# Causal mask of two heads in four: a VectorE add into PSUM in place of a TensorE matmul

## The chip, the cores and the metric

The kernel runs on one core of a Trainium2 chip. The metric is device time in microseconds (us), median of three runs. The core has five engines with queues of their own: TensorE (PE in the profile, its weight loads PEld), VectorE (DVE), ScalarE (ACT), GpSimd (POOL) and SyncE (SP, which here issues only DMAs). They meet by semaphores alone. The program is written by hand, engine by engine: each engine's order is fixed.

## The reference, cut to what matters

The layer is `x + attn(norm(x)) * silu(ffn(norm(x)))` for 4 sequences of 1024 tokens, width 512; the feed-forward part is a mixture of 8 experts, two for each token. The change lies in the attention part, which has 16 query heads in 4 groups of 4, and one key and value head for each group:

```python
q = (x @ Wq).reshape(B, S, N_HEADS, HEAD_DIM).transpose(0, 2, 1, 3)
k = (x @ Wk).reshape(B, S, N_KV_HEADS, HEAD_DIM).transpose(0, 2, 1, 3)
v = (x @ Wv).reshape(B, S, N_KV_HEADS, HEAD_DIM).transpose(0, 2, 1, 3)
q = q * cos + _rotate_half(q) * sin
k = k * cos + _rotate_half(k) * sin
scores = jnp.einsum('bhqd,bhkd->bhqk', q, k) / scale
causal = jnp.tril(jnp.ones((S, S), dtype=bool))
scores = jnp.where(causal[None, None], scores, -jnp.inf)
attn = jax.nn.softmax(scores, axis=-1)
out = jnp.einsum('bhqk,bhkd->bhqd', attn, v)
return out.transpose(0, 2, 1, 3).reshape(B, S, N_HEADS * HEAD_DIM) @ Wo
```

## The kernel before

Three stages run one after the other: `stage_route` (to some 158 us), `stage_experts` (to some 2125 us) and `stage_attention` (from 2130 us to the end). Only the last is touched.

**Rounds and steps.** The attention stage goes through 16 rounds, one for each sequence (batch) and group of heads, and a round through 8 steps i = 0 to 7. Step i takes the 128 queries of tile i and the keys of tiles 0 to i, so its scores are (i + 1) * 128 columns wide. Nearly every product is made of three matmuls of split numbers (high * high, low * high, high * low), to come near f32. `rounds` (L1048) writes a body of the steps 3, 4, 5, 6, 7 and then 0, 1, 2 of the next round. For each of the first three batches a loop of three such bodies (back edge at L1062) is followed by one body with the work of the batch's end in it (gather L1197, mix L1560 and L1562, silu L1441, gate L1570 to L1574; back edge of the loop over batches L1061). Then a loop of three bodies for the last batch (L1065) and a last round written out.

**What PE does in a step.** It turns the probabilities of step i (`turn`, L1298), projects the next tile's queries (`q_part`, L1234) and its key and value (`kv`, L1249), makes the scores of the heads 2 and 3 (`scores`, L1284), multiplies turned probabilities by values (`use`, L1310) and the result by Wo (`wo_part`, L1327), turns the next queries and keys (`turn_qk`, L1260 and L1265), and makes the scores of the heads 0 and 1 of the next step last. `slot_plan` (L903) spreads the pieces between the turns by a list of costs; it does not know of masks.

**The mask.** The last columns of a row of scores, the tile in which keys and queries are the same 128, need the causal mask. The three matmuls leave their PSUM group open there, and a fourth one, a mask of 0 and a large negative number turned through an identity, adds it (L1287): one 128-column matmul with a weight load of its own for each head and step, so 32 a round and 512 in all.

**What follows a row of scores.** DVE takes the row's maximum from PSUM (`maximum`, L1513), ACT the exponential with its sum (`exp`, L1407), DVE the reciprocal for two heads at once (L1518), POOL scales the probabilities (L1162), and only then can PE turn them. The scores have two PSUM tiles, `a_ps0` for the heads 0 and 2 and `a_ps1` for 1 and 3: PE writes head h + 2 when the exponential of head h is done.

**The other work on the same engines.** Each projection goes through DVE as well: two multiplies for the rotation (`rope`, L1489 and L1493), then two adds on POOL (L1169 for the queries, L1172 for the key). The turned queries and keys are split by ACT (`keep_qk`, L1402) and DVE (L1535: `a_qtl`, then `a_ktl`), the turned probabilities by ACT (L1417) and DVE (L1525: `a_ptl`), and the result by ACT (L1423) and DVE (L1540: `a_otl`). In step 6 the weights of the next round are split (`split_qkv`: ACT L1430 `a_wh`, DVE L1549 `a_wl`), in step 2 those of Wo (ACT L1437, DVE L1554 `a_wol`). DVE's queue in a step has the maximum of head 2 behind the rotation of the queries, that of head 3 after it, and those of the heads 0 and 1 at the end.

**Waits that matter below.** `scores` for head 0 waits for the count of `a_ktl` splits (`qk_lo`, L1272), so a new step's scores stand behind DVE's L1535. `wo_part` of head 0 waits for the rotations (`q_roped`, `k_roped`), since its PSUM tile `a_pm` is the one that the projections used.

Of the kernel before, what the change touches and what calls it, by code (L numbers as in the profile page):

```python
# [23 lines left out]
ALU = mybir.AluOpType  # L24
# [3 lines left out]
P = 128  # L28
# [910 lines left out]
def stage_attention(nc, x, wq, wk, wv, wo, tables, out, sc, early):  # L939
# [15 lines left out]
    with ExitStack() as ctx:  # L955
        def sb(name, shape, dt=F32):
            return ctx.enter_context(nc.sbuf_tensor(name, shape, dt))

        def sem(name):
            return ctx.enter_context(nc.semaphore(name))  # L960

        def bank(name, n=512):
            return ctx.enter_context(nc.psum_tensor(name, [P, n], F32))
# [3 lines left out]
        mask = sb("a_mask", [P, P])  # L967
# [34 lines left out]
        p_s = [bank(f"a_ps{n}", 1024) for n in range(2)]  # L1002
# [13 lines left out]
        q_roped, k_roped, q_added, k_added = sem("a_q_roped"), sem("a_k_roped"), sem("a_q_added"), sem("a_k_added")  # L1016
        v_hi, v_split = sem("a_v_hi"), sem("a_v_split")
        qk_turned, qk_hi, qk_lo = sem("a_qk_turned"), sem("a_qk_hi"), sem("a_qk_lo")
        scored, maxed, exped = sem("a_scored"), sem("a_maxed"), sem("a_exped")
        inverted, normed = sem("a_inverted"), sem("a_normed")  # L1020
        p_turned, p_hi, p_lo, p_used = sem("a_p_turned"), sem("a_p_hi"), sem("a_p_lo"), sem("a_p_used")
        o_hi, o_lo = sem("a_o_hi"), sem("a_o_lo")
# [6 lines left out]
        block = ctx.enter_context(nc.Block())  # L1029

        def count(it, i):

            return STEPS * it + i
# [7 lines left out]
        def begun(it, i, n=1):  # L1041

            return not isinstance(it, int) or count(it, i) >= n
# [180 lines left out]
        def _(pe):  # L1224
# [42 lines left out]
            def scores(it, i, h):  # L1267

                t4 = 4 * count(it, i)
                if h == 0:  # L1270
                    pe.wait_ge(qk_lo, 2 * count(it, i) + 2)
                if i == STEPS // 2 and h == 1:  # L1272
                    pe.wait_ge(v_kept, count(it, i))
                    pe.wait_ge(k_roped, count(it, i))
                dst = p_s[h % 2]
                if h >= 2 or begun(it, i):
                    pe.wait_ge(exped, t4 + h - 1)
                width = (i + 1) * P
                for a in range(0, width, 512):
                    b = min(a + 512, width)  # L1280
                    diagonal = b == width
                    parts = ((qth, kth), (qth, ktl), (qtl, kth))
                    for n, (q, k) in enumerate(parts):
                        last = nc.tensor.matmul(dst[:, a:b], q[:, h, :], k[:, a:b],  # L1284
                                                start=(n == 0), stop=(n == 2 and not diagonal))
                    if diagonal:
                        last = nc.tensor.matmul(dst[:, b - P:b], ident_r[:, :], mask_r[:, :], start=False, stop=True)  # L1287
                last.then_inc(scored, 1)

# [42 lines left out]
            def step(it, i, val=True, cur=True, nx=True, wo=True, c=None):  # L1332
# [8 lines left out]
                for k, names in enumerate(plan):  # L1341
                    for d in range(DC):
                        if f"q{d}" in names:
                            q_part(nit, ni, d, m_free)
                    if "kv" in names and KV_ASIDE[ni]:
                        kv(nit, ni)
                    if "s2" in names:
                        scores(it, i, 2)
                    if "kv" in names and not KV_ASIDE[ni]:
                        kv(nit, ni)  # L1350
                    if "s3" in names:
                        scores(it, i, 3)
                    for h in range(2):
                        if f"w{h}" in names:
                            wo_part(wit, wi, h, nx, ni)
                    if k < tiles - 1:
                        use(pit, pi, k)
                    if k + 2 < tiles:
                        turn(pit, pi, k + 2)
# [8 lines left out]
                if nx:  # L1368
                    scores(nit, ni, 0)
                    scores(nit, ni, 1)  # L1370
# [114 lines left out]
        def _(dve):  # L1485
# [24 lines left out]

            def maximum(it, i, h):
                dve.wait_ge(scored, 4 * count(it, i) + h + 1)
                nc.vector.tensor_reduce(nmax[i % 2][:, h:h + 1], p_s[h % 2][:, 0:(i + 1) * P], AX_X, ALU.max,  # L1513
                                        negate=True).then_inc(maxed, 1)

# [60 lines left out]
            def step(it, i, val=True, cur=True, nx=True, wo=True, c=None):  # L1576
# [13 lines left out]
                for k, names in enumerate(plan):  # L1590
                    if f"q{DC - 1}" in names:
                        rope_q(nit, ni)
                    if "kv" in names and KV_ASIDE[ni]:
                        rope_k(nit, ni)
                    if "s2" in names:
                        maximum(it, i, 2)
                    if "kv" in names and not KV_ASIDE[ni]:
                        rope_k(nit, ni)
                    if "s3" in names:
                        maximum(it, i, 3)  # L1600
                    if k + 2 < tiles:
                        keep_p(pit, pi, k + 2)
                    for d in range(DC):
                        if split[d] == k and nx_round(it):
                            split_qkv(it + 1, d)
# [10 lines left out]
                if nx:  # L1616
                    maximum(nit, ni, 0)
                    maximum(nit, ni, 1)
# [15 lines left out]
def build(nc, x, wq, wk, wv, wo, gate_w, w1, w2, w3, tables, out):  # L1634
    with ExitStack() as ctx:
        sc = Scratch(nc, ctx)
        stage_route(nc, x, gate_w, sc)
        early = Early(nc, ctx)
        stage_experts(nc, w1, w2, w3, wq, wk, wv, tables, sc, early)
        stage_attention(nc, x, wq, wk, wv, wo, tables, out, sc, early)  # L1640
# [26 lines left out]
```

## Time and profile before

| | us |
|---|---|
| median of three runs | 4406.39 (4405.1 to 4410.22) |
| profiled execution, its own time | 4415.04 |
| its span | 4412.8 |
| of the span: attention stage | about 2270 |
| PE busy, whole span | 4178.2 (95%) |
| DVE busy | 2436.8 (55%) |
| ACT busy | 1885.0 (43%) |
| POOL busy | 938.5 (21%) |

The profile is of one execution. Its engines' busy times are sums over instructions; a matmul's end is modelled, and successive ones overlap, so what a matmul costs is the distance from its start to the next one's start and not its duration. In a timeline row, the figure in square brackets is how long the engine stood still before the instruction and what released it; "issue" there means that nothing in the profile was waited for. PEclk is the clock that TensorE was granted, as a share of 2.4 GHz.

### The profile page before, as it was taken

What the parts mean: (1) busy time and instruction counts of PE and PEld (TensorE: products, weight loads), DVE (VectorE), ACT (ScalarE), POOL (GpSimd) and SP (SyncE); (2) the same over time, 40 slices, a digit from 0 to 9 for tenths busy, and PEclk for the clock granted to TensorE, in tenths of its full rate; (3) what the DMA queues carried; (4) which work ended last, traced back from release to release, by engine and by line L of the source; (5) the groups of instructions that cost most, each with busy time, mean ns of one, the idle gap of its engine ahead of it and who ended that gap; (6) DMA issues with size and microseconds to landing.
All of it is one profiled execution on the core that took longest, in us unless ns stands there. A gap on an engine that the chain in (4) does not pass through costs nothing.

```text
span 4412.8 us, 65129 instructions
## 1 busy us (share of the span) xinstructions
PE 4178.2 (95%) x21938; PEld 3599.2 (82%) x21938; DVE 2436.8 (55%) x4352; ACT 1885.0 (43%) x3872; POOL 938.5 (21%) x1315
## 2 busy tenths in 40 slices
PE   5699999999999999999899998999989999899997
PEld 4588888888889999999788887888878888787885
DVE  6544444434344444444566666666666666666566
ACT  2333333333334444434344455444554444544444
POOL 5200000000000000000232343333433333323333
PEclk8799999999999999999999999999999999999999
DMA  7653333333334444444300022000130002200002
GB/s 255 203 172 117 116 110 115 116 112 114 109 105 155 137 144 140 152 145 140 89 25 10 24 67 87 11 24 24 55 99 11 24 14 65 82 27 25 16 21 66
DMA packets 302638, 388.31 MB, mean 88 GB/s; under 512 B 14096, under 2 KB 205584, under 8 KB 302480
## 3 DMA queue, kind: packets, MB, share of 16 engines
q1 hardware_dynamic: 282080, 331.02, 23.5%
q0 software_dynamic: 11520, 37.76, 3.0%
q10 hardware_dynamic: 8880, 17.56, 1.0%
q8 instruction: 82, 1.34, 0.1%
q14 instruction: 76, 0.62, 0.0%
HBM read 327.76 MB, written 58.53 MB: 88 GB/s over the span
## 4 chain that ended last, share of the span: by engine, by line
PE 41%; issue 4%; DVE 3%; ACT 2%; DMA 1%; POOL 0%; DVEq 0%; ACTq 0%; POOLq 0%; SPq 0%
PE a_ps L1284 9%; PE a_po L1310 8%; PE a_pm L1234 7%; PE a_pm L1327 6%; PE a_ppt L1298 5%; PE a_pm L1249 3%; PE a_ps L1249 1%; PE a_ppt L1260 1%; PE a_ps L1287 1%; ACT a_wh L1430 1%; DVE a_nmax L1513 1%; DMA a_yg<-expert_out,a_idx 1%; DVE a_wl L1549 0%; ACT a_prob L1407 0%; DVE a_ptl L1525 0%
## 5 line engine op out<-in xcount | busy, mean ns | idle before, releaser
L767 PE MATMUL e_up<-e_xth,e_up_hi 128*128 128x512 f32 (+1 forms) x2128 | 775.1, 364 | 4.6 <-DVE e_xtl L856 4.6
L767 PE MATMUL e_up<-e_xtl,e_up_hi 128*128 128x512 f32 (+1 forms) x2128 | 775.0, 364 | 0.0
L767 PE MATMUL e_up<-e_xth,e_up_lo 128*128 128x512 f32 (+1 forms) x2128 | 774.3, 364 | 0.0
L863 DVE TENSOR_TENSOR e_h<-e_up,e_gate 128x512 f32<-128x512 f32 (+1 forms) x266 | 167.1, 628 | 1085.3 <-ACT e_gate L815 1085.3
L815 ACT ACTIVATE e_gate<-e_up 128x512 f32<-128x512 f32 (+1 forms) x266 | 145.7, 548 | 1150.3 <-PE e_up L767 1150.3
L1162 POOL TENSOR_SCALAR a_prob<-a_prob,a_recip 128x896 f32<-128x896 f32 (+7 forms) x512 | 395.7, 785 | 972.9 <-DVE a_recip L1518 972.0
L1525 DVE TENSOR_TENSOR a_ptl<-a_ppt,a_pth 128x512 fp32r<-128x512 f32 x576 | 386.2, 686 | 330.2 <-ACT a_pth L1417 330.2
L1417 ACT ACTIVATE a_pth<-a_ppt 128x512 fp32r<-128x512 f32 x576 | 331.1, 596 | 530.8 <-PE a_ppt L1298 530.8
L1407 ACT ACTIVATE a_prob<-a_ps,a_nmax 128x896 f32<-128x896 f32 (+7 forms) x512 | 379.2, 742 | 294.6 <-DVE a_nmax L1513 294.5
L767 PEld LDWEIGHTS e_up<-e_xth,e_up_hi 128*128 128x128 f32 x2128 | 400.1, 188 | 54.0 <-issue 5.0
L767 PEld LDWEIGHTS e_up<-e_xth,e_up_lo 128*128 128x128 f32 x2128 | 400.0, 188 | 48.4
L767 PEld LDWEIGHTS e_up<-e_xtl,e_up_hi 128*128 128x128 f32 x2128 | 399.8, 188 | 43.8
L1513 DVE TENSOR_REDUCE a_nmax<-a_ps 128x1 f32<-128x896 f32 (+7 forms) x512 | 375.5, 751 | 43.2 <-PE a_ps L1287 37.0
L730 POOL COPY e_idx<-slots 128x4 int32 x20 | 4.0, 201 | 1786.0 <-PE e_up L754 1785.2
L779 PE MATMUL e_py<-e_down_hi,e_hth 128*128 128x512 f32 x938 | 367.9, 392 | 1.1
L779 PE MATMUL e_py<-e_down_hi,e_htl 128*128 128x512 f32 x938 | 367.7, 392 | 0.0
L779 PE MATMUL e_py<-e_down_lo,e_hth 128*128 128x512 f32 x938 | 367.1, 391 | 0.0
L1298 PE MATMUL a_ppt<-a_ident,a_prob 128*128 128x128 f32 x2304 | 331.1, 275 | 16.8 <-issue 15.1
L849 DVE TENSOR_TENSOR e_up_lo<-e_raw,e_up_hi 128x512 fp32r<-128x512 f32 x540 | 336.7, 685 | 11.6 <-ACT e_up_hi L801 11.4
L1284 PE MATMUL a_ps<-a_kth,a_qth 128*128 128x512 f32 (+3 forms) x768 | 282.8, 368 | 47.1 <-DVE a_ktl L1535 46.9
L1298 PEld LDWEIGHTS a_ppt<-a_ident,a_prob 128*128 128x128 f32 x2304 | 272.0, 141 | 65.2 <-issue 16.2
L801 ACT ACTIVATE e_up_hi<-e_raw 128x512 fp32r<-128x512 f32 x540 | 295.0, 622 | 17.4 <-DMA e_raw<-in_L_ffn_w 17.4
(245 smaller groups left out, 8520.7 us busy)
## 6 DMA issues: line engine op xcount, KB each, us to landing
e_raw<-in_L_ffn_w SPq DMA_DIRECT2D x405, 512.0 KB, 3.8
a_raw<-in_L_attn_Wq SPq DMA_DIRECT2D x16, 1024.0 KB, 5.2
a_raw<-in_L_attn_Wo SPq DMA_DIRECT2D x16, 1024.0 KB, 5.4
expert_out<-e_yo ACTq DMA_DIRECT2D x10, 1024.0 KB, 6.1
r_xin<-in_L_attn_x SPq DMA_DIRECT2D x8, 1024.0 KB, 7.6
xn_rows<-r_xn SPq DMA_DIRECT2D x8, 1024.0 KB, 5.1
xt_hi<-r_xth SPq DMA_DIRECT2D x8, 1024.0 KB, 12.8
xt_lo<-r_xtl SPq DMA_DIRECT2D x8, 1024.0 KB, 13.2
```

What stands on the lines that cost most here:

```text
L767: last = nc.tensor.matmul(p_up[m % 2][k][:, 0:n], ws[:, m % ROOM, k, d, :], xs[:, d, 0:n], start=(i == 0), stop=(i == 3 * DC - 1))
L779: last = nc.tensor.matmul(p_y[b][:, :], hs[m % 2][:, b * P:(b + 1) * P], ws[:, m % ROOM, :], start=(m == 0 and i == 0), stop=(m == MT - 1 ...
L849: nc.vector.tensor_tensor(place(up_lo, down_lo, k, m), halves(k, n), place(up_hi, down_hi, k, m).bitcast(F32), ALU.subtract).then_inc(lo_d ...
L1162: nc.gpsimd.tensor_scalar(a, a, recip[i % 2][:, h:h + 1], 1.0, ALU.mult, ALU.mult).then_inc(normed, 1)
L1234: last = nc.tensor.matmul(p_m[:, :], a[:, d, t], w[:, d, 0:GROUP * HD], start=(d == 0 and n == 0), stop=(d == DC - 1 and n == 2))
L1284: last = nc.tensor.matmul(dst[:, a:b], q[:, h, :], k[:, a:b], start=(n == 0), stop=(n == 2 and not diagonal))
L1298: last = nc.tensor.transpose(p_pt[r % 2][:, h * P:(h + 1) * P], prob[i % 2][:, h, k * P:(k + 1) * P], ident[:, :])
L1310: last = nc.tensor.matmul(p_o[:, :], v[:, k, :], p[n % 2][:, :], start=(k == 0 and m == 0), stop=(k == i and m == 2))
L1407: nc.scalar.activation(prob[i % 2][:, h, 0:n], p_s[h % 2][:, 0:n], ACT.Exp, bias=nmax[i % 2][:, h:h + 1], accum_out=total[i % 2][:, h:h + ...
L1417: nc.scalar.activation(pth[n % 2][:, :], p_pt[r % 2][:, :], ACT.Copy).then_inc(p_hi, 1)
L1513: nc.vector.tensor_reduce(nmax[i % 2][:, h:h + 1], p_s[h % 2][:, 0:(i + 1) * P], AX_X, ALU.max, negate=True).then_inc(maxed, 1)
L1525: nc.vector.tensor_tensor(ptl[n % 2][:, :], p_pt[r % 2][:, :], pth[n % 2][:, :].bitcast(F32), ALU.subtract).then_inc(p_lo, 1)
```

## The change

For the heads 2 and 3 (the second user of each PSUM score tile) the mask matmul is left out, and the PSUM group closes with the third matmul. Instead DVE, at the head of `maximum`, adds the f32 mask `a_mask` to the 128 diagonal columns where they stand in PSUM, counts that on a new semaphore `masked`, waits for it on its own queue, and then takes the maximum. Heads 0 and 1 keep the matmul. 256 of the 512 mask matmuls go, and 256 adds come.

```diff
@@ scores, on TensorE
                     for n, (q, k) in enumerate(parts):
                         last = nc.tensor.matmul(dst[:, a:b], q[:, h, :], k[:, a:b],
-                                                start=(n == 0), stop=(n == 2 and not diagonal))
-                    if diagonal:
+                                                start=(n == 0), stop=(n == 2 and not (diagonal and h < 2)))
+                    if diagonal and h < 2:
                         last = nc.tensor.matmul(dst[:, b - P:b], ident_r[:, :], mask_r[:, :], start=False, stop=True)
                 last.then_inc(scored, 1)
@@ maximum, on VectorE
                 dve.wait_ge(scored, 4 * count(it, i) + h + 1)
+                if h >= 2:
+                    block = p_s[h % 2][:, i * P:(i + 1) * P]
+                    nc.vector.tensor_tensor(block, block, mask[:, :], ALU.add).then_inc(masked, 1)
+                    dve.wait_ge(masked, 2 * count(it, i) + h - 1)
                 nc.vector.tensor_reduce(nmax[i % 2][:, h:h + 1], p_s[h % 2][:, 0:(i + 1) * P], AX_X, ALU.max,
                                         negate=True).then_inc(maxed, 1)
```

On PE, here in step 6 of a body, the scores of head 2 (896 columns, in 512 and 384) stand between a use and the next. Before:

```order
L1234 MATMUL a_pm<-a_wh,a_xtl 128x512
L1277 REGISTER_ALU
L1284 MATMUL a_ps<-a_kth,a_qth 128x512
L1284 MATMUL a_ps<-a_ktl,a_qth 128x512
L1284 MATMUL a_ps<-a_kth,a_qtl 128x512
L1284 MATMUL a_ps<-a_kth,a_qth 128x384
L1284 MATMUL a_ps<-a_ktl,a_qth 128x384
L1284 MATMUL a_ps<-a_kth,a_qtl 128x384
L1287 MATMUL a_ps<-a_mask_r,a_ident_r 128x128
L1308 REGISTER_ALU
L1310 MATMUL a_po<-a_pth,a_vh 128x512
```

And now:

```order
L1234 MATMUL a_pm<-a_wh,a_xtl 128x512
L1277 REGISTER_ALU
L1284 MATMUL a_ps<-a_kth,a_qth 128x512
L1284 MATMUL a_ps<-a_ktl,a_qth 128x512
L1284 MATMUL a_ps<-a_kth,a_qtl 128x512
L1284 MATMUL a_ps<-a_kth,a_qth 128x384
L1284 MATMUL a_ps<-a_ktl,a_qth 128x384
L1284 MATMUL a_ps<-a_kth,a_qtl 128x384
L1308 REGISTER_ALU
L1310 MATMUL a_po<-a_pth,a_vh 128x512
```

One row has gone and nothing has changed places; with its weight load that is two instructions. A body of eight steps has 16 such rows fewer. The steps written out ahead of the first loop have 6 fewer, the first loop's body and the batch-end body 16 each, so the loop at L1065 starts 38 rows, or 76 instructions, earlier.

On DVE, at the end of step 6, the maximum of head 3 stands between the first and the second part of the split of the next round's weights (`a_wl`). Before:

```order
L1548 ISA
L1549 TENSOR_TENSOR a_wl<-a_raw,a_wh 128x768
L1512 REGISTER_ALU
L1513 TENSOR_REDUCE a_nmax<-a_ps 128x1
L1524 REGISTER_ALU
L1525 TENSOR_TENSOR a_ptl<-a_ppt,a_pth 128x512
L1548 REGISTER_ALU
L1549 TENSOR_TENSOR a_wl<-a_raw,a_wh 128x768
```

And now, the lines of the file four further down:

```order
L1552 ISA
L1553 TENSOR_TENSOR a_wl<-a_raw,a_wh 128x768
L1512 REGISTER_ALU
L1515 TENSOR_TENSOR a_ps<-a_ps,a_mask 128x128
L1517 TENSOR_REDUCE a_nmax<-a_ps 128x1
L1528 REGISTER_ALU
L1529 TENSOR_TENSOR a_ptl<-a_ppt,a_pth 128x512
L1552 REGISTER_ALU
L1553 TENSOR_TENSOR a_wl<-a_raw,a_wh 128x768
```

The add stands ahead of the maximum, in the same place of the queue; the probabilities' split and the rest of the weights' split move behind both. ACT, POOL and SP keep their order.

## Rows read from the trace of the kernel before

**Rows 1.** Windows, all engines, attention stage: length, busy (x) of PE, PEld, DVE, ACT, POOL, PEclk, DMA share, GB/s.

```profile
2140.00:4412.00 2272.00, 2136.24 (x12084) 1822.00 (x12084) 1462.70 (x2652) 1083.28 (x2326) 779.95 (x1152) 0.98 0.13 40
```

**Rows 2.** Timeline of PE (start, duration): step 7 (wide scores), then step 0 (narrow).

```profile
2962.49 0.39 PE L1284 MATMUL a_ps<-a_kth,a_qtl 128*128 128x512 f32 x1
2962.72 0.22 PE L1287 MATMUL a_ps<-a_mask_r,a_ident_r 128*128 128x128 f32 x1
...
2963.07 0.40 PE L1310 MATMUL a_po<-a_ptl,a_vh 128*128 128x512 f32 x1
...
2979.49 0.28 PE L1287 MATMUL a_ps<-a_mask_r,a_ident_r 128*128 128x128 f32 x1
2979.60 0.27 PE L1284 MATMUL a_ps<-a_kth,a_qth 128*128 128x128 f32 x1
```

**Rows 3.** Groups of DVE by line and shape, attention: busy us, mean ns, idle before.

```profile
L1535 DVE TENSOR_TENSOR a_ktl<-a_ppt,a_kth 128x128 fp32r<-128x128 f32 x127 | 35.6, 281 | 0.0
```

**Rows 4.** Timeline of DVE, mix at a batch's end: a pair where one needs the other.

```profile
3194.22 0.48 DVE L1560 TENSOR_SCALAR a_yg<-a_yg,a_wcol 128x512 f32<-128x512 f32 x1
3194.74 0.75 DVE L1562 SCALAR_TENSOR_TENSOR a_yg<-a_yg,a_wcol 128x512 f32<-128x512 f32 x1
```

**Rows 5.** Timelines of POOL and PE: step 7's last scaling, then its first turns.

```profile
2966.26 2.23 POOL L1162 TENSOR_SCALAR a_prob<-a_prob,a_recip 128x1024 f32<-128x1024 f32 x2 [4.32 <-DVE a_recip L1518]
...
2969.53 1.06 PE L1298 MATMUL a_ppt<-a_ident,a_prob 128*128 128x128 f32 x8
```

**Rows 6.** Timelines of PE and DVE, the end of step 6 and the start after.

```profile
2947.16 0.49 PE L1284 MATMUL a_ps<-a_kth,a_qth 128*128 128x512 f32 x1 [1.75 <-DVE a_ktl L1535]
...
3075.56 1.08 DVE L1513 TENSOR_REDUCE a_nmax<-a_ps 128x1 f32<-128x896 f32 x1
...
3081.82 0.28 DVE L1535 TENSOR_TENSOR a_ktl<-a_ppt,a_kth 128x128 fp32r<-128x128 f32 x1
...
3082.23 0.49 PE L1284 MATMUL a_ps<-a_kth,a_qth 128*128 128x512 f32 x1 [1.75 <-DVE a_ktl L1535]
```

**Rows 7.** Timelines of PE and PEld, where PE waits in steps 1, 2, 3 and 4.

```profile
2994.88 0.44 PEld L1260 LDWEIGHTS a_ppt<-a_ident,a_qk 128*128 128x128 f32 x4 [0.20 <-POOL a_qk L1169]
...
3006.85 0.50 PE L1327 MATMUL a_pm<-a_woh,a_oth 128*128 128x512 f32 x1 [1.55 <-DVE a_rs L1493]
...
3021.44 0.47 PE L1327 MATMUL a_pm<-a_woh,a_oth 128*128 128x512 f32 x1 [0.30 <-DVE a_rs L1493]
...
3178.76 0.49 PE L1284 MATMUL a_ps<-a_kth,a_qth 128*128 128x512 f32 x1 [0.62 <-DVE a_ktl L1535]
```

**Rows 8.** Lines L1062 and L1065: PE's branches, duration ns min/median/max, first and last.

```profile
L1062 PEldq COMPARE_BRANCH  x9: 76/211/233, 2315.1 to 3706.6; - x9
...
L1065 PEldq COMPARE_BRANCH  x3: 83/3707/3780, 3992.4 to 4279.0; - x3
```

**Rows 9.** Timeline of PE, rounds of the last loop.

```profile
3928.14 0.49 PE L1284 MATMUL a_ps<-a_kth,a_qth 128*128 128x512 f32 x1 [1.75 <-DVE a_ktl L1535]
...
3999.67 0.69 PE L1298 MATMUL a_ppt<-a_ident,a_prob 128*128 128x128 f32 x2 [5.29 <-issue]
...
4071.46 0.49 PE L1284 MATMUL a_ps<-a_kth,a_qth 128*128 128x512 f32 x1 [1.75 <-DVE a_ktl L1535]
```

**Rows 10.** DMA: 40 slices of 2181 to 2316 us, then PE's queue, 3992 to 4135.

```profile
GB/s 0 0 0 0 5 0 0 2 0 0 0 7 0 0 0 0 0 0 7 0 53 257 0 5 0 0 0 0 0 2 5 0 0 0 0 5 2 0 163 303
...
q8 instruction: 9, 0.15, 0.5%
```

**Rows 11.** Windows of PE: length, busy us (x instructions), PEclk, DMA share, GB/s.

```profile
3077.20:3082.20 5.00, 3.28 (x17) 1.00 0.00 0
3082.00:3087.00 5.00, 4.77 (x26) 1.00 0.64 210
3273.00:3278.00 5.00, 2.53 (x16) 1.00 0.79 242
3278.00:3283.00 5.00, 4.99 (x19) 0.66 0.00 0
```

More of the change, by code:

```diff
@@ L1018, in stage_attention @@
         qk_turned, qk_hi, qk_lo = sem("a_qk_turned"), sem("a_qk_hi"), sem("a_qk_lo")
-        scored, maxed, exped = sem("a_scored"), sem("a_maxed"), sem("a_exped")
+        scored, masked, maxed, exped = sem("a_scored"), sem("a_masked"), sem("a_maxed"), sem("a_exped")
         inverted, normed = sem("a_inverted"), sem("a_normed")
```

## The prediction

> **What bounds the kernel now.** The windows come first. In the attention stage PE is busy 2136 of 2272 us and DVE 1463 [rows 1]: TensorE is the bound, and an engine with a third of its time free is asked to take work from it. So a mask matmul taken away is worth its own PE time wherever PE isn't about to wait for something that the change leaves where it was. The second view is the timeline of PE, read for its figures in square brackets. In an ordinary round (12 of the 16) PE stands still three times: 1.75 us at the start of step 7's scores, for `a_ktl` of DVE [rows 6]; 1.55 us in step 2 and 0.30 us in step 3, both before `wo_part`, for the rotation `a_rs` of DVE [rows 7]. The third view is the branches: the loop at L1062 goes back in 0.2 us, the one at L1065 takes 3.7 us for two of its three branches [rows 8].
>
> **What a mask costs PE.** Not its 0.22 us of duration. Wide scores: a score matmul starts at 2962.49, the mask at 2962.72, and the second matmul behind it at 2963.07. That is 0.58 us for two 512-column matmuls and a mask, and two such matmuls alone are 2 x 0.23 = 0.46, so the mask costs 0.12. Narrow scores: 2979.49 to 2979.60, 0.11 [rows 2]. I take 0.115. All 256 would be worth 29.4 us, which is the ceiling of this term. For a stream of pairs of a weight load and a 128-column matmul the Trainium skill gives some 81 ns a pair ("TensorE: Matmul & The Clock Gate", section on the gap between matmuls issued back to back); by that the 163 masks that survive below would bring 5.5 us less, and both rows here speak against it.
>
> **What the add costs DVE.** No instruction of the trace writes PSUM from DVE. The nearest row reads 128 PSUM columns and an SBUF operand and writes SBUF: 281 ns [rows 3]. The maximum that follows must wait for it on a semaphore; where one DVE instruction waits for the one before, it starts 0.04 us after its end (3194.22 + 0.48 = 3194.70, then 3194.74) [rows 4]. So 0.32 us a head, less the little that neighbours overlap: I take 0.31. The lower bound is the duration alone, 0.28; the upper one, if writing to PSUM were as dear again as all the rest, 0.6. 256 x 0.31 = 79 us is more DVE work, which only counts where DVE is late.
>
> **Where the saving survives.** The masks of heads 2 and 3, 16 in a round, by step.
> - Steps 0, 4, 5 and 7: no wait of PE lies behind them in the step, so both are kept, 8 in all. The adds delay the maximum, exponential, reciprocal and scaling by 0.31 at most. At the tightest of these ends, step 7's, POOL is done at 2966.26 + 2.23 = 2968.49 and PE turns at 2969.53 [rows 5]: 1.0 us of PE work covers it. With that cover gone each add would cost 0.31 on PE.
> - Step 1: the turn of the next queries has a load that already waits 0.20 us for POOL [rows 7], and its matmuls start only 0.08 later. PE would come 0.23 earlier and POOL not. Of 2 masks I keep 0.7.
> - Step 2: both lie before the wait of 1.55, whose chain (projection of keys, ACT's copy, rotation on DVE) starts before the masks on PE. Both are lost; the wait grows by them.
> - Step 3: the mask of head 3 lies before the wait of 0.30; head 2's lies ahead of the projection that this wait hangs on and is kept. 1.
> - Step 6: head 2 kept, head 3 lost in the wait of 1.75. 1.
>
> Together 10.7 masks, 1.23 us a round. Against them stands one add. The chain that ends the wait at the start of step 7's scores is: first part of `a_wl`, maximum of head 3 (starts 3075.56, 1.08 us), its exponential on ACT, behind which ACT makes three more parts of `a_wh` and DVE of `a_wl`, then the splits of queries and key, the last, `a_ktl`, at 3081.82, PE at 3082.23 [rows 6]. DVE reads the maximum there without standing idle before it, so the add of 0.31 goes on PE's path in full, ahead of everything. The gap becomes 1.75 + 0.31 + 0.115 = 2.18 us. An ordinary round gains 1.23 - 0.31 = 0.92, twelve rounds 11.0.
> The three rounds with a batch's end and PE going on behind them have more waits, 0.62 us among them at the end of step 4 for the same `a_ktl` [rows 7], behind a maximum of head 3 as well. There I count 9 masks and two adds, 1.04 - 0.62 = 0.4 each, 1.2 in all; 0.8 for the last round. **Masks and adds together: 13.0 us.**
>
> **The branches.** The two slow branches of L1065 cost more than their 3.7 us. From one start of step 7's scores to the next are 4071.46 - 3928.14 = 143.32 us in the last loop [rows 9], with a wait of 5.29 for nothing that the profile shows, and 3082.23 less 2947.16 = 135.07 in an inner round [rows 6]: 8.2 us each, two of them, 16.4. In the last loop PE's instruction queue loads 9 packets a pass; where instructions run straight on, its packets (the 5s and 7s of the row, at the slices 4, 11, 18, 23, 29 and 35 of 3.4 us) come every 21 us, 135 / 21 = 6.4 to a body [rows 10]. The loop at L1062 has a body as long but goes back in 0.2 us [rows 8]. So a body of 6.4 packets is held or not by where in a packet it starts. Call that place x, in packets: the body touches 7 packets for x up to 0.6 and 8 beyond, and I read the rows as "7 are held, 8 are not". A body is some 1,640 instructions (756 pairs and their waits), a packet 1,640 / 6.4 = 256. The last loop starts two bodies, 12.84 packets, behind the inner one. The inner one is held (x at most 0.6) and the last isn't (x + 0.84 beyond 0.6, less 1), which leaves x between 0 and 0.16. With the change a body is 32 instructions shorter, 6.28 packets, and held for x up to 0.72; the inner loop starts 12 instructions (0.05) earlier, the last one 76 (0.30). So the last loop's place becomes x + 0.54, between 0.54 and 0.70: held for every x. **Both slow branches should go, 16.4 us.** The Trainium skill, page "Runtime: NRT & Kernel Launch", section "Instruction fetch mechanics", has blocks of 16 KiB or 256 instructions and 128 KiB of them for PE, and a stall where a branch is taken to a block that isn't held. Eight blocks that hold a loop over eight would have no slow branch here; rows 8 and 9 show one.
>
> **The clock.** A longer wait can cost a second time. In the 5 us up to the end of the 1.75 us wait PE is busy 3.28 us, and the clock after it stays at 1.00, 2.4 GHz; in the 5 us before 3278 it is busy 2.53 us, and the clock after falls to 0.66 of the window, part of it at 1.2 GHz [rows 11]. That costs 5 x 0.34 = 1.7 us. With the change the 5 us before step 7 hold 3.28 - 0.43 = 2.85 us of work, between the two. Thirteen boundaries are of this kind. I count a drop behind two of them, 3.4 us.
>
> **Sum.** 13.0 + 16.4 - 3.4 = 26.0 us. The profiled execution, 4415.04 us, would become 4389.0; it lies 8.65 above the median, and since no term depends on that difference I take the 26.0 off the median: 4406.4 - 26.0 = **4380.4 us**.
>
> **The rivals.**
> - *The clock falls behind most of the boundaries.* For it: 2.85 is nearer to 2.53 than to 3.28. Against: it is still more work than stood ahead of any fall of the clock that I found between rounds. Ten drops cost 17 us: 4394; all thirteen 4399.
> - *The slow branches stay* (the rule on packets is wrong, or a wait of another engine shows beneath): 4380.4 + 16.4 = 4396.8.
> - *The change does less than it says:* the add costs 0.6, or PE finds new waits behind the maxima of heads 2 and 3. The term of 0.31 doubles (+4.5 us), and steps 5 and 7 give back a mask's worth each: about 4388.
> - *The other side: the inner loop stops being held.* Its start moves 0.05 of a packet towards the packet before; if x is under 0.05, the body crosses one edge more. Its two backward branches in each of three batches would each cost the 8.2 us of those at L1065: six, +49.2, so 4380.4 + 49.2 = 4430. That alone turns the result round. Evenly spread over 0 to 0.16 this would be three cases in ten. Against it: the first packet in the straight pass lands in slice 4, 14 to 17 us after the body starts at 2180, of 21 a packet, which puts x at its upper end.
>
> **How the numbers follow.** The forecast's own case gets 0.62, with 4370 to 4388; many drops 0.12; slow branches kept 0.10; dearer add or new waits 0.06; inner loop not held 0.08; something unnamed 0.02. The forecast and the dearer add are faster by over 0.2% (8.8 us, about what a measurement of this kernel can tell from no change; the bound is 4397.6), as are most of the cases with many drops and half of those with the branches kept: 0.80. Within 0.2%: 0.11. Slower: 0.09. The range goes from 4370 to 4397 and takes in the first four.
>
> **What would show it.** PE's branches at L1065 all at 0.2 us or less, its queue with no packets in the last two passes of that loop, and rounds there as long as the inner ones. Inner rounds of 134.15 us. At the start of step 7's scores a wait of 2.1 to 2.2 us; in step 2 one of 1.75 to 1.8. DVE's adds near 0.28 us, its maxima 0.31 us later. PEclk under 1.00 behind a few of these boundaries only. A branch at L1062 of 3 us or more, or the clock under 1.00 in every round, would make the prediction wrong; so would a wait for POOL's scaling, which no ordinary round has now.

## The result and the profile after

The changed kernel takes **4399.67 us** (median of 16 runs, 4397.98 to 4402.77) against 4407.93 us before (median of 16, 4405.1 to 4410.22): a ratio of 0.9981, interval 0.9974 to 0.9988, or 8.3 us less. The forecast was 26.0 us less, 4380.4 us, in a range of 4370 to 4397 us. The gain is real, but a third of what was forecast, and the measured time lies above the range.

| us | before | after |
|---|---|---|
| median of 16 runs | 4407.93 | 4399.67 |
| profiled execution, its own time | 4415.04 | 4402.73 |
| its span | 4412.8 | 4401.0 |
| PE busy, attention | 2136 | 2121 |
| DVE busy, attention | 1463 | 1532 |

The windows of the attention stage, as in [rows 1] (PE, PEld, DVE, ACT, POOL busy, PEclk), and the branches of the last loop, as in [rows 8]:

```profile
2140.00:4401.00 2261.00, 2120.74 (x11828) 1795.37 (x11828) 1532.37 (x2906) 1087.39 (x2326) 780.85 (x1152) 0.98 0.13 40
```

```profile
L1065 PEldq COMPARE_BRANCH  x3: 76/209/213, 3995.8 to 4267.5; - x3
```

PE has 256 matmuls fewer, DVE is busy 70 us longer, and the loop at L1065 goes back in 0.2 us each time. Next the timelines of DVE and PE at the start of step 7's scores, to be laid beside [rows 6]:

```profile
3074.83 0.29 DVE L1515 TENSOR_TENSOR a_ps<-a_ps,a_mask 128x128 f32<-128x128 f32 x1
3075.16 1.09 DVE L1517 TENSOR_REDUCE a_nmax<-a_ps 128x1 f32<-128x896 f32 x1
...
3081.42 0.28 DVE L1539 TENSOR_TENSOR a_ktl<-a_ppt,a_kth 128x128 fp32r<-128x128 f32 x1
...
2811.81 0.49 PE L1284 MATMUL a_ps<-a_kth,a_qth 128*128 128x512 f32 x1 [2.20 <-DVE a_ktl L1539]
...
2946.07 0.49 PE L1284 MATMUL a_ps<-a_kth,a_qth 128*128 128x512 f32 x1 [2.20 <-DVE a_ktl L1539]
...
3081.83 0.49 PE L1284 MATMUL a_ps<-a_kth,a_qth 128*128 128x512 f32 x1 [2.20 <-DVE a_ktl L1539]
```

The add takes 0.33 us from its start to the maximum's, and the wait behind it is 2.20 us. Now compare the rounds: from 2811.81 to 2946.07 are 134.26 us, and from 2946.07 to 3081.83 are 135.76. The work is the same. The windows of PE right behind each of the twelve such waits, all but those at a batch's end, (length, busy, PEclk) tell the two apart:

```profile
2250.40:2255.40 5.00, 5.00 (x18) 0.66 0.61 210
2386.20:2391.20 5.00, 5.00 (x18) 0.66 0.59 210
2522.00:2527.00 5.00, 4.96 (x27) 1.00 0.61 210
2811.80:2816.80 5.00, 4.99 (x27) 1.00 0.61 210
2946.10:2951.10 5.00, 5.00 (x18) 0.66 0.60 210
3081.80:3086.80 5.00, 4.97 (x27) 1.00 0.59 210
3373.00:3378.00 5.00, 5.00 (x19) 0.66 0.64 210
3508.70:3513.70 5.00, 5.00 (x27) 1.00 0.57 210
3642.90:3647.90 5.00, 5.00 (x18) 0.66 0.59 210
3930.50:3935.50 5.00, 5.00 (x18) 0.66 0.62 213
4066.20:4071.20 5.00, 4.97 (x18) 0.66 0.62 210
4202.10:4207.10 5.00, 5.00 (x18) 0.66 0.77 262
```

Behind eight of the twelve, TensorE runs part of the 5 us at 1.2 GHz in place of 2.4 and gets through 18 matmuls instead of 27. Before, all twelve had 1.00. Each costs 1.5 us, the difference of the two rounds.

**Where the 11.8 us between the two spans come from.** The two rounds of the last loop took 4214.66 - 3928.14 = 286.5 us and now take 4202.08 - 3930.46 = 271.6. Of these 14.9 us, 1.6 are masks less adds and two falls of the clock take 3.0 away, so the branches gave 16.3. Against them stand nine falls of the clock that were not there before, the eight and one behind the wait of step 2 at 3141, 13.5 us, and one behind the start of the scores at 3785, which stood there before and is now 1.0 us longer: in the 10 us behind it PEclk is 0.73, where it was 0.83. Together that is 14.5. The remainder, 11.8 - 16.3 + 14.5 = 10.0, is what I put down to masks and adds. It is a remainder of one pair of executions, with every fall taken at the 1.5 us of one pair of rounds.

### The profile page after: what moved, and what is told of

Its sections match the earlier page's. It is cut to its first block, busy times and chain, and to the rows that moved or that the text cites. A ratio compares the mean times of both kernels' runs of the same rounds, so it can differ in the third digit from the quotient of the medians.

```text
span 4401.0 us, 64903 instructions
## 1 busy us (share of the span) xinstructions
PE 4162.8 (95%) x21682; PEld 3572.0 (81%) x21682; DVE 2506.6 (57%) x4608; ACT 1889.2 (43%) x3872; POOL 939.0 (21%) x1315
## 4 chain that ended last, share of the span: by engine, by line
PE 41%; DVE 4%; issue 3%; ACT 2%; POOL 0%; DMA 0%; DVEq 0%; ACTq 0%; POOLq 0%; SPq 0%
PE a_ps L1284 9%; PE a_po L1310 8%; PE a_pm L1234 7%; PE a_pm L1327 6%; PE a_ppt L1298 5%; PE a_pm L1249 3%; PE a_ps L1249 1%; PE a_ppt L1260 1%; DVE a_nmax L1517 1%; ACT a_wh L1430 1%; PE a_ps L1287 0%; ACT a_prob L1407 0%; ACT L1441 0%; DVE a_wol L1558 0%; DVE a_wl L1553 0%
```

## The experiments

**The place of the loops.** Waits that are met at once, added to PE's queue ahead of the loops, shift the start of every loop of PE. Two of them make one instruction: with 88 waits in place of 40 the trace shows 24 more semaphore instructions on that line. First 40 waits, 20 instructions, to the kernel before and then to the changed one:

```diff
             pe.wait_ge(ident_done, 2)
+            for _ in range(40):
+                pe.wait_ge(ident_done, 2)
             pe.wait_ge(ident_split, 1)
```

> The kernel before, with 20 instructions (waits that are met at once) added to PE's queue ahead of the loops of the attention stage; the masks stay as they were. Theory (the two slow branches of the loop at L1065 come from where in a 16 KB packet its body starts): both branches fall from 3.7 to 0.2 us, the last loop's rounds take 135.1 us in place of 143.3, and the time is 16.4 us less than before, about 4391.5. Rival (the branches went with the masks for another reason, such as a shorter body alone): no change, 4408.

4401.67 us against 4409.11, ratio 0.9981 (0.9972 to 0.9991). The branches:

```profile
L1065 PEldq COMPARE_BRANCH  x3: 76/209/220, 3991.5 to 4267.2; - x3
```

So the place alone makes them fast. But the gain is 7.4 us where 16.4 was expected: the rounds there took 138.55 and 137.16 us, not 135.1. What is left of the stall is DVE's (its timeline and PE's, just behind the branch):

```profile
3996.77 0.69 DVE L1527 TENSOR_TENSOR a_ptl<-a_ppt,a_pth 128x512 fp32r<-128x512 f32 x1 [2.24 <-issue]
3999.11 0.69 DVE L1527 TENSOR_TENSOR a_ptl<-a_ppt,a_pth 128x512 fp32r<-128x512 f32 x1 [1.65 <-issue]
...
4001.11 0.39 PE L1249 MATMUL a_pm<-a_wh,a_xth 128*128 128x256 f32 x1 [2.09 <-DVE a_rs L1495]
```

DVE stands still for nothing that the profile shows, as PE did, and PE then waits for DVE. The two rounds differ by a fall of the clock behind that wait in the first of them only:

```profile
4001.11:4006.11 5.00, 5.00 (x21) 0.66 0.00 0
4139.33:4144.33 5.00, 4.70 (x26) 1.00 0.00 0
```

So DVE's stall costs 2.1 us by itself (137.16 against 135.07) and 3.5 with the fall. In the kernel before, DVE shows no such wait at this place, and I take it to have been hidden behind PE's own 5.29 us [rows 9]. The changed kernel has neither stall: its adds lengthened DVE's loops and moved them too. Which of these two removes DVE's, no run separates.

> The changed kernel with the same 20 instructions ahead of the loops. Theory of the place: the last loop's body again touches one packet more than is held, its branches take 3.7 us again, and the time is 16 us above that of the change, about 4416, slower than before. Rival: no change, 4400.

4402.12 us, ratio 0.9985 (0.9975 to 0.9995), and the branches stayed at 0.2 us. That was a miss. With the first run it narrows the place x down instead: in the packets of the prediction, a last loop held at x + 0.92 before and at x + 0.62 after the change leaves x between 0.08 and 0.10. Then 20 instructions are too few, and 44 are enough:

> The changed kernel with 44 instructions (met waits) ahead of PE's loops in place of the 20 of the run before, which left the last loop held. Theory of the place, with the place as the runs so far leave it (held at 165, 185 and 5 of 256 in PE's program, not held at 241): at 209 the body touches one packet more than is held; the branches at L1065 take 3 us or more again, the rounds there 143 us, time 15 us above the change: 4415. Rival (a shorter body alone is enough to be held): 4401.

```profile
L1065 PEldq COMPARE_BRANCH  x3: 83/4667/4724, 3995.9 to 4275.4; - x3
```

```profile
4000.79 0.43 PE L1298 MATMUL a_ppt<-a_ident,a_prob 128*128 128x128 f32 x2 [2.91 <-issue]
```

4410.57 us, 1.0003 of before (0.9994 to 1.0013): the slow branches are back and the whole gain of the change is gone. The theory of the place holds, but the time is 4 us under the 4415 expected: its price was too high again. The rounds are 138.25 and 139.51 us in place of 134.3 and, with a fall of the clock, 135.8: about 4 us each for PE alone, and the first run has 2.1 and, with a fall, 3.5 for DVE alone. I take the 8.2 of the kernel before to be both engines together, with the fall of the clock behind the long wait.

**The clock.** The third run takes the add out of the one place where it lies on PE's path:

```diff
-                    if diagonal and h < 2:
+                    if diagonal and (h < 2 or (h == 3 and i == 6)):
...
-                if h >= 2:
+                if h >= 2 and not (h == 3 and i == 6):
                     block = p_s[h % 2][:, i * P:(i + 1) * P]
-                    nc.vector.tensor_tensor(block, block, mask[:, :], ALU.add).then_inc(masked, 1)
-                    dve.wait_ge(masked, 2 * count(it, i) + h - 1)
+                    nc.vector.tensor_tensor(block, block, mask[:, :], ALU.add).then_inc(masked, 2 if i == 6 else 1)
+                    dve.wait_ge(masked, 2 * count(it, i) + (2 if i == 6 else h - 1))
```

> The changed kernel, but the mask of head 3 in step 6 is given back to the matmul, so that no add stands in the chain ahead of a_ktl. Theory (the add of 0.31 us lengthens the wait of 1.75 to 2.20 and thereby drops the clock behind 8 of 13 boundaries, 1.6 us each): wait 1.75 to 1.8, clock 1.00 behind all ordinary boundaries, 13 x 0.31 + 8 x 1.6 = 16.8 us less than the change: about 4383 (16 more if the last loop's start, which moves by 4 instructions, is not held any more). Rival (the clock falls because PE has less work all over): the clock falls as often, only 4 us less, 4396.

**4385.15 us**, ratio 0.9946 (0.9929 to 0.9963): 24.0 us under its runs of before, where the change was 8.3 under its own, so 15.7 us better than the change. The wait, and two of the twelve windows behind it, which all have 1.00:

```profile
2939.23 0.49 PE L1284 MATMUL a_ps<-a_kth,a_qth 128*128 128x512 f32 x1 [1.76 <-DVE a_ktl L1539]
```

```profile
2805.30:2810.30 5.00, 4.96 (x27) 1.00 0.62 210
2939.20:2944.20 5.00, 4.97 (x27) 1.00 0.66 210
```

Fifteen masks of sixteen are still with DVE here, so it is not the lighter load of PE all over that drops the clock at the boundaries. The waits elsewhere are not safe, though: behind the wait of step 2 the clock fell in three of the twelve ordinary rounds of this run, with a wait no longer than the one at the boundaries (one of them, and the window behind it):

```profile
2998.48 0.51 PE L1327 MATMUL a_pm<-a_woh,a_oth 128*128 128x512 f32 x1 [1.75 <-DVE a_rs L1493]
2998.50:3003.50 5.00, 5.00 (x17) 0.66 1.02 310
```

The fourth run does the reverse: all masks with TensorE, and one add in front of that one maximum.

```diff
                 dve.wait_ge(scored, 4 * count(it, i) + h + 1)
+                if i == 6 and h == 3:
+                    block = p_s[h % 2][:, i * P:(i + 1) * P]
+                    nc.vector.tensor_tensor(block, block, mask[:, :], ALU.add).then_inc(masked, 1)
+                    dve.wait_ge(masked, count(it, 0) // STEPS + 1 if isinstance(it, int) else it + 1)
```

> The kernel before with all its mask matmuls, and one DVE add of the mask (so it is added twice) with its wait, for head 3 in step 6 only. Theory: the wait at the start of step 7 grows from 1.75 to 2.06; 13 x 0.31 = 4.0 us, and the clock falls behind some of the 13 boundaries, but fewer than the 8 of the change, 3 to 6: 4408 + 4 + 5 to 10 = 4417 to 4422. Rival (clock tied to the missing matmuls): no fall of the clock, 4412.

4430.09 us, ratio 1.0046 (1.0029 to 1.0063): **16 adds in all cost 21 us**. The wait and the windows behind it and the next:

```profile
2953.76 0.49 PE L1284 MATMUL a_ps<-a_kth,a_qth 128*128 128x512 f32 x1 [2.09 <-DVE a_ktl L1539]
```

```profile
2953.80:2958.80 5.00, 5.00 (x18) 0.66 0.58 210
3090.80:3095.80 5.00, 5.00 (x18) 0.66 0.67 210
```

The clock fell behind 9 of the 12 waits, where I had given it 3 to 6, and the time is 8 us above the range expected. 12 x 0.34 + 9 x 1.5 = 17.6 us; the two profiled executions are 17.4 apart in their spans (4430.2 and 4412.8), and the medians 21. Last, the change with no add at all, so that the causal mask of the heads 2 and 3 is left out altogether:

```diff
-                if h >= 2:
-                    block = p_s[h % 2][:, i * P:(i + 1) * P]
-                    nc.vector.tensor_tensor(block, block, mask[:, :], ALU.add).then_inc(masked, 1)
-                    dve.wait_ge(masked, 2 * count(it, i) + h - 1)
```

> The changed kernel without DVE's adds; the causal mask of the heads 2 and 3 is left out altogether, so only the cost of the add is taken away. Theory: the wait at the start of step 7 is 1.75 + 0.115 = 1.87 us, the clock falls behind 0 to 4 of the 12 ordinary boundaries, and 12 x 0.33 + 4 to 8 times 1.6 us are saved: 4383 to 4389. Rival (the adds cost in other places too): under 4380.

4392.64 us, ratio 0.9962 (0.9947 to 0.9976), above the range that I gave. The wait was 1.87 as foreseen, and the clock fell behind 5 of 12, with no add anywhere. The 0.11 us by which the missing mask matmul lengthens the wait is enough for that. Two starts of step 7's scores and, further on, a wait behind the last loop's branch:

```profile
2384.93 0.49 PE L1284 MATMUL a_ps<-a_kth,a_qth 128*128 128x512 f32 x1 [1.87 <-DVE a_ktl L1535]
2518.80 0.49 PE L1284 MATMUL a_ps<-a_kth,a_qth 128*128 128x512 f32 x1 [1.87 <-DVE a_ktl L1535]
...
3991.01 0.39 PE L1249 MATMUL a_pm<-a_wh,a_xth 128*128 128x256 f32 x1 [2.09 <-DVE a_rs L1493]
```

The last row has the main reason for the miss: without the adds DVE's program is as long as before, and its stall at the last loop's branch is back (rounds of 137.3 and 138.7 us). The round from 2384.93 to 2518.80, with no fall of the clock in it, is 133.87 us; one of the third run, with 15 of its 16 adds, 133.89 (2805.34 to 2939.23). So the 15 adds that are not ahead of `a_ktl` cost PE nothing in an ordinary round.

**A kernel without that wait.** ACT and DVE split three of four parts of the next round's weights between the maximum of head 3 and `a_ktl`, which PE needs first. Here they go behind it, on both engines:

```diff
                     for d in range(DC):
-                        if split[d] == k and nx_round(it):
+                        if split[d] == k and d == 0 and nx_round(it):
                             split_qkv(it + 1, d)
...
                 if nx:
                     keep_qk(nit, ni)
+                for d in range(1, DC):
+                    if split[d] is not None and nx_round(it):
+                        split_qkv(it + 1, d)
```

> The changed kernel with three of the four parts of the next round's weight split moved, on ACT and DVE, from ahead of the splits of queries and key in step 6 to behind them. Theory: a_ktl is ready some 2.5 us earlier, PE's wait of 2.20 is gone, the clock falls at none of the boundaries, and 12 x 2.2 + 8 x 1.6 + a little in the batch-end rounds are saved: about 4358. Rival (the rest of the split delays the maxima of step 7 or the next projections, so that the wait only moves): 4385 or more.

> The kernel before with the same move of the weight split. Theory: the wait of 1.75 is gone in 12 rounds, 4408 - 21 = 4387, or less with the batch-end rounds. With the run of the changed kernel it tells what the change is worth once the add is off PE's path: 12 x 1.4 for 11 to 12 masks a round + 10 to 16 for the branches, 25 to 33 us. Rival (the change is worth nothing even there): less than 10 us between the two.

4373.10 us (0.9917, 0.9901 to 0.9934) and 4395.31 us (0.9970, 0.9958 to 0.9981), 15 and 8 us above what was expected. No fall of the clock behind any of the twelve boundaries in either, and no wait for `a_ktl` there; but a part of it came back elsewhere. In the changed kernel (DVE and PE, step 7):

```profile
3073.00 3.32 DVE L1556 TENSOR_TENSOR a_wl<-a_raw,a_wh 128x768 fp32r<-128x768 f32 x3
...
3077.45 2.34 DVE L1520 TENSOR_REDUCE a_nmax<-a_ps 128x1 f32<-128x1024 f32 x2
...
3080.42 0.69 DVE L1532 TENSOR_TENSOR a_ptl<-a_ppt,a_pth 128x512 fp32r<-128x512 f32 x1 [0.63 <-ACT a_pth L1417]
...
3081.16 0.50 PE L1310 MATMUL a_po<-a_pth,a_vh 128*128 128x512 f32 x1 [1.62 <-DVE a_ptl L1532]
```

DVE now reaches `a_ptl` late, and PE waits 1.62 us for it, without a fall of the clock; in the kernel before with the same move it waits 1.18 us there, where it had waited 1.75 for `a_ktl`. Between the two kernels lie 22.2 us, less than the 25 to 33 expected, and most of that is the branches again: the two rounds of the last loop take 267.4 us in the one and 283.3 in the other. An ordinary round takes 133.64 and 134.47 us, so with the wait gone the change is worth 0.83 a round, no more than with it (0.81), and not 1.4. Two more moves, on the changed kernel: the second part of the split back into idle time ahead of `a_ktl`, and in step 2 the queries' rotation ahead of three parts of Wo's split (the core of both; on DVE the second part goes behind the last split of the probabilities, and on both engines only the last two parts behind the splits of queries and key):

```diff
@@ ACT, step 6
                     if "s3" in names:
+                        if split[0] is not None and nx_round(it):
+                            split_qkv(it + 1, 1)
                         exp(it, i, 3)
@@ DVE, step 2
-                    for h in range(GROUP):
-                        split_wo(it, h)
+                    split_wo(it, 0)
                 for k, names in enumerate(plan):
                     if f"q{DC - 1}" in names:
                         rope_q(nit, ni)
+                        if i == 2 and cur:
+                            for h in range(1, GROUP):
+                                split_wo(it, h)
```

> The changed kernel with the weight split of step 6 spread: on ACT the second part ahead of the exponential of head 3 and the third and fourth behind the splits of queries and key, on DVE the second part behind the split of the probabilities and the last two behind a_ktl. Moving three parts had left a new wait of 1.62 us in step 7 for a_ptl, because DVE reached it late. Theory (one part of 0.9 us fits into time in which ACT and DVE stood idle ahead of a_ktl): no wait for a_ktl, the wait for a_ptl falls to about 0.7, 12 x 0.9 = 11 us less than with three parts moved: about 4362. Rival (a_ktl becomes late again by the part moved back): no gain, 4373 or more.

> The same, and in step 2 DVE's rotation of the queries goes ahead of the second to fourth part of the split of Wo. Theory: a_rs is ready some 2.4 us earlier, the wait of 1.74 us there is gone in all rounds: 15 x 1.7 = 25 us less, about 4337. Rival (wo_part of head 1 then waits for the second part of a_wol, or the maxima come too late for the next step): less than 8 us, 4354 or more.

> The kernel before with both moves, all masks with TensorE. Theory: with the waits gone the change is worth its masks, nearly 16 x 0.115 = 1.8 us a round in place of the 0.8 it had, 15 x 1.8 + 10 to 15 for the branches: this kernel 37 to 42 us slower than the changed one with the same moves, about 4376. Rival (DVE is now the later engine in places, and its adds cost something there): a difference under 30 us.

The first alone gives **4361.44 us** (0.9886, 0.9869 to 0.9902), as expected, with a wait for `a_ptl` of 0.89. With the second 4359.95 us (0.9886, 0.9869 to 0.9902), no better: its rival was right, for another reason than it named. The waits of PE over the attention stage, first without and then with the second move (total, times, longest):

```profile
PE a_pm L1327 <- DVE a_rs L1497: 30.6, 31, 1.7
PE a_ps L1284 <- DVE a_ktl L1543: 23.0, 26, 1.7
PE a_ppt L1260 <- POOL a_qk L1169: 9.6, 5, 2.7
```

```profile
PE a_ps L1284 <- DVE a_ktl L1543: 32.1, 38, 1.7
PE a_ppt L1260 <- POOL a_qk L1169: 13.8, 8, 2.7
PE a_ppt L1265 <- POOL a_qk L1172: 8.9, 13, 0.7
PE a_pm L1327 <- DVE a_rs L1497: 5.8, 16, 0.4
```

Of the 25 us taken from the wait for `a_rs`, 22 came back in waits for the turned queries and keys: the key's rotation now stands behind Wo's split, and POOL's adds and `a_ktl` come later. The kernel before with both moves takes 4380.07 us (0.9934, 0.9918 to 0.9951), 20 us above the changed one, not the 37 to 42 expected; again the rival is nearer. Nor do the 20 us come from the masks. The starts of step 7's scores in the last loop, two of the kernel before with PE's stall between them, then two of the changed kernel:

```profile
3892.07 0.39 PE L1284 MATMUL a_ps<-a_kth,a_qth 128*128 128x512 f32 x1
3965.03 1.97 PE L1298 MATMUL a_ppt<-a_ident,a_prob 128*128 128x128 f32 x8 [6.49 <-issue]
4034.14 0.39 PE L1284 MATMUL a_ps<-a_kth,a_qth 128*128 128x512 f32 x1
...
3893.96 0.39 PE L1284 MATMUL a_ps<-a_kth,a_qth 128*128 128x512 f32 x1
4026.85 0.39 PE L1284 MATMUL a_ps<-a_kth,a_qth 128*128 128x512 f32 x1
```

That is 142.07 us against 132.89; with the second such round the last loop makes 19.1 us, more than the 17.1 between the two spans. An ordinary round still gains 0.45 us (132.92 for 133.37), but of the rounds that start at a batch's end two take 144.7 and 144.8 us in the kernel before and 146.1 in the changed one, and the three that end there 138.0 and 138.7. With both moves, masks and adds outside the last loop bring nothing; what the rounds around a batch's end lose by was not taken apart.

## Why the prediction was wrong

**What held.** The mask's price and the add's: 0.31 forecast, 0.33 found. The path of the one add that counts, through the maximum of head 3 to `a_ktl`: a wait of 2.18 us forecast, 2.20 found; 1.75 to 1.8 in step 2 forecast, 1.74 found. Every other add is hidden, as the comparison of 133.87 and 133.89 us shows. A clean round is 134.26 us where 134.15 was forecast, a gain of 0.81 in place of 0.92. In all, masks and adds brought some 10.0 us of the 13.0.

**The step that failed: "I count a drop behind two of them, 3.4 us."** Behind the wait of 2.20 us the clock fell at eight of twelve boundaries (there are twelve, not thirteen), one more fall came elsewhere and one grew: 14.5 us in place of 3.4. The mechanism was on record, and as a rival with 0.12; the term was mis-sized by a factor of four, through its count, as its single price, 1.7, was close to the 1.5 measured. The evidence was two rows far apart, 3.28 us of work in 5 us with no fall and 2.53 with one, and 2.85 between them. I put the case near the harmless end, and no row said so. One row of the kernel before, which the prediction did not use, spoke against it. In the first round of the stage there is more work than 2.85 us ahead of a wait of 1.50 us, and the clock fell behind it:

```profile
2150.60:2155.60 5.00, 2.92 (x24) 0.99 0.00 0
2155.60:2160.60 5.00, 4.98 (x21) 0.67 0.00 0
```

The experiments settle the cause. The add alone, ahead of that one maximum, brings falls at 9 boundaries; with add and matmul of that one head and step both put back to where they were before the change there are none; with both left out there are 5. So the falls come with the lengthening of that one wait: the add gives it 0.33 us, and the missing matmul 0.11 more, which by itself is not harmless either. Why one of two equal waits has a fall behind it and the other not stays open.

**A second miss, in the reference point.** I took the sum off the median. The profiled execution of before was 7.1 us above the later median of its kernel, and that of the changed kernel 3.1 above its own, so 12.3 us between the two executions are 8.3 between the medians. What the extra 7 us of the execution of before are, the runs don't show. So of the 19.3 us between forecast and measurement, 11.1 are the clock's, 3.0 those of masks and adds, 3.5 lie between the executions and the medians, and 1.5 between the median that I started from (4406.39) and the later one (4407.93).

**The branches** went as forecast, 16.3 us in the trace for 16.4. The reasoning on packets held for the change and for two of the three shifts; the third was too small because I had put x "at its upper end" from the slice in which a packet landed; it is 0.08 to 0.10. Of the Trainium skill's blocks of 256 instructions ("Runtime: NRT & Kernel Launch", "Instruction fetch mechanics") the runs agree in this much: a shift of 44 instructions in PE's queue alone switches branches of 0.2 us to 4.7. But I had put the whole price down to PE. DVE had a stall of its own, 2.1 us a pass and 3.5 with a fall of the clock, and it went with the adds: with them taken out again it is back. The prediction did not look at DVE's program, so a part of the 16.3 was right by luck. The rival "the inner loop stops being held" needed x under 0.05 and would have been worth +49 us: the changed kernel's inner loop starts 0.03 to 0.05 of a packet, some 8 to 13 instructions, behind an edge. That was luck.

**What became of the gain, then:** of the change proper, some 10 us of masks less adds were more than paid back by 14.5 us of slower clock, and what is left is the branches', most of which 20 padding instructions give to the kernel before as well (4401.67 us). As a way to take work from TensorE the change as it stands brought nothing. With head 3 of step 6 left out it brings 24.0 us, of which some 16 are the branches'.

## What to carry to other kernels

Before work is moved off the bound engine, look for the one copy of it that lands in a chain that the bound engine already waits for, and leave that copy where it was: here one add in sixteen, with its matmul, made a difference of 16 us, twice what the other fifteen brought besides the branches (24.0 less some 16). Where a wait grows on TensorE, price the clock with it, and where the rows do not tell whether it falls, count the falls at both ends of the range. Changing the number of instructions ahead of or inside a loop of an engine can make its branches slow or fast, here PE's by place and DVE's with the adds, so look at each engine's branches, and try a pure shift before the difference is put down to the edit. Do that for every comparison: in three pairs of kernels here most of the difference lay in two branches.

## What the runs showed of the hardware

- How often the clock fell behind the twelve boundary waits, by the wait's length: 1.75 and 1.76 us, 0 of 12 in each of three kernels; 1.87 us, 5; 2.09 us, 9; 2.20 us, 8, 7 and 6 in three kernels. The instructions around it were nearly the same; within one kernel some of equal waits had it and some didn't. The length alone does not decide: behind the wait of step 2, at 1.74 and 1.75 us, the clock fell in 1 ordinary round of 12 in the changed kernel and in 3 of the run with head 3 of step 6 back on PE, and at 1.55 us in none.
- A DVE add of 128 x 128 f32 that writes PSUM in place takes about as long as the split that reads PSUM and writes SBUF, 290 ns beside the 281 of [rows 3]:

```profile
L1515 DVE TENSOR_TENSOR a_ps<-a_ps,a_mask 128x128 f32<-128x128 f32 x256 | 74.3, 290 | 2.0
```

- Slow branches of two engines in one round don't simply add up: some 4 us a pass for PE alone, 2.1 for DVE alone and 3.5 with a fall of the clock, 8.2 in the kernel before, with the clock that fell behind the long wait.
